# An RWKV layer with a gated MLP and expert lookup on eight cores: the down projection of the first ten hidden chunks moved to the first stage

### What does this kernel compute?

```python
xn = layernorm(x)                                   # x: (8, 2048, 1024) f32
# recurrent branch: token-shift mixes, three 1024x1024 projections, a scan, Wo
s = (sigmoid(xr @ Wr.T) * wkv(w, u, xk @ Wk.T, xv @ Wv.T)) @ Wo.T
# expert branch: product keys, top 8 of 16384 experts for each of 4 heads
q = xn @ Wq.T                                       # -> scores, indices (b, t, 4, 8)
w = silu(einsum('btd,bthkd->bthk', xn, down_embed[indices])) * softmax(scores)
experts = einsum('bthk,bthkd->btd', w, up_embed[indices])
# gated MLP, INTER = 4096
mlp = (silu(xn @ Wg.T) * (xn @ Wu.T)) @ Wd.T
out = x + s * silu(mlp + experts)
```

### What was edited?

The 16 pairs of hidden chunks are split. The first five pairs (10 chunks) are kept in SBUF for all 2048 tokens; when they are complete, 16 new "down" units in stage 1 (one for each tile of 128 tokens: 10 chunks by two halves, 20 matmuls of 512 columns) project them with ten chunks of `Wd` that are loaded in stage 1. ScalarE and VectorE each copy half of the result to bf16, and it is stored to HBM, 16 stores of 256 KB. The other 11 pairs stay in SBUF. Stage 1 has 144 units in place of 128, 4 or 5 a step, and the table casts are paced by unit. In stage 2 a tile's partial sum is loaded (256 KB, one buffer) and added by two matmuls with the identity; 22 chunks of the down projection are left for each tile, and 30 casting loads of `Wd` and `Wo`. The gather ring has 9 slots in place of 11, at other addresses, and no gather starts before the k, v and r projections end.

```diff
-RING = 4
 NCH = 2 * NEXP // 128
 NTAB = 6
-TAB0 = 40
-TAB_PAIR = 15
-NSLOT = 11
+NSLOT = 9
 NG = 32
-HALF = 10
 ND = 8
-
-
-A_RING = 0
-A_TOUT = A_RING + RING * 4096
-A_WK = A_TOUT + RING * 2048
+NPA = 5
+NICA = 2 * NPA
+NICB = NIC - NICA
...
-B_SLOT = [i * 4096 for i in range(6)] + [A_WV + 8192 + i * 4096 for i in range(4)] + [A_MIX - 4096]
-B_PD = A_WV + 6 * 4096
...
+B_SLOT = [A_WR + i * 4096 for i in range(NSLOT)]
+B_PD = A_WR + NSLOT * 4096
...
-    d_h1 = nc.dram_tensor("h1_scr", [NT, 128, 2 * HALF * 128], BF16, kind="Internal").ap()
+    d_ya = nc.dram_tensor("ya_scr", [NT, 128, D], BF16, kind="Internal").ap()
...
+    order = []
+    for i in range(4 * NPAIR):
+        order += [("mlp", i, 0), ("mlp", i, 1)]
+        if NPA * 4 - 3 <= i < NPA * 4 + NB:
+            k = i - (NPA * 4 - 3)
+            first = (0, 2, 4, 8, 8, 10, 12, 16)
+            order += [("down", t, 0) for t in range(first[k], first[k + 1] if k < 6 else 16)]
+    assert len(order) == 128 + NT and [x[1] for x in order if x[0] == "down"] == list(range(NT))
+    at = {x: n for n, x in enumerate(order)}
+    NUN = len(order)
...
+    def units(u):
+        return range(9 * u // 2, 9 * (u + 1) // 2)
...
-        e.wait_ge(pe_k, NU)
+        e.wait_ge(pe_q, 4 * NB)
         load_xt(0)
...
-        for pair in range(2, NPAIR + 1):
-            for _ in range(TAB0 if pair == 2 else TAB_PAIR):
-                if n < NCH:
-                    cast_tab(n)
-                    n += 1
-            if pair < NPAIR:
-                e.wait_ge(pe_u, 8 * (pair - 1))
-                for c in range(4 * pair, 4 * pair + 4):
-                    load_gu(c)
+        for pair in range(2, NPAIR):
+            end = at["mlp", 4 * (pair - 2) + 3, 1] + 1
+            while n < 2 + 83 * end // 45:
+                cast_tab(n)
+                n += 1
+            e.wait_ge(pe_u, end)
+            for c in range(4 * pair, 4 * pair + 4):
+                load_gu(c)
+            if pair == 3:
+                for c in range(NICA):
+                    e.dma_start(out=wda[c], in_=d_wd[c]).then_inc(ld_wda[c], 16)
...
-            if c == NIC:
+                e.wait_ge(pe_u, NUN)
+            if c == NICB:
...
-                if n == 6:
+                if n == 0:
...
-        def gu_unit(i, j):
-            pair, b = i // 4, i % 4
-            n = 2 * i + j
-            for s, ps, bank, done in ((0, ps_g, ac_sg, pe_g), (1, ps_u, dv_h1, pe_u)):
-                c = 4 * pair + 2 * j + s
-                e.wait_ge(ld_gu[c % 8], 16 * (c // 8 + 1))
-                if n >= 2:
-                    e.wait_ge(bank, n - 1)
-                unit(ps[n % 2], gu_w[c % 8], xn_rhs(b)).then_inc(done, 1)
+        def mlp_unit(n):
+            what, i, j = order[n]
+            if n >= 2:
+                e.wait_ge(ac_sg, n - 1)
+                e.wait_ge(dv_h1, n - 1)
+            if what == "mlp":
+                pair, b = i // 4, i % 4
+                for s, ps, done in ((0, ps_g, pe_g), (1, ps_u, pe_u)):
+                    c = 4 * pair + 2 * j + s
+                    e.wait_ge(ld_gu[c % 8], 16 * (c // 8 + 1))
+                    unit(ps[n % 2], gu_w[c % 8], xn_rhs(b)).then_inc(done, 1)
+                return
+            e.wait_ge(dv_h1, at["mlp", 4 * (NPA - 1) + i // 4, 1] + 1)
+            for s, ps, done in ((0, ps_g, pe_g), (1, ps_u, pe_u)):
+                for ic in range(NICA):
+                    if i == 0 and s == 0:
+                        e.wait_ge(ld_wda[ic], 16)
+                    mm = e.matmul(ps[n % 2], h1_tile(ic // 2, i, ic % 2), wda[ic][:, ts(s, 512)], start=(ic == 0),
+                                  stop=(ic == NICA - 1))
+                mm.then_inc(done, 1)
...
-                        if ic in (0, HALF):
-                            h = 2 * t + ic // HALF
-                            e.wait_ge(ld_h1[h % 3], 16 * (h // 3 + 1))
-                        if ic < 2 * HALF:
-                            lhsT = h1t[(2 * t + ic // HALF) % 3][:, ts(ic % HALF)]
-                        else:
-                            if ic == 2 * HALF and t == 0:
-                                e.wait_ge(dv_h1, 4 * NIC)
-                            lhsT = h1_pair(ic // 2, t // 4)[:, t % 4, ic % 2, :]
+                        if ic == 0:
+                            e.wait_ge(ld_ya, 16 * (t + 1))
+                            if t == 0:
+                                e.wait_ge(dv_h1, NUN)
+                            for n in range(2):
+                                mm = e.matmul(ps_e[t % 3][:, ts(n, 512)], c_identb[:], yat[:, ts(n, 512)],
+                                              start=(wd_tiles[w] == (w,)), stop=False)
+                            mm.then_inc(pe_ya, 1)
+                        lhsT = h1_tile(NPA + ic // 2, t, ic % 2)
...
         def hidden(n):
+            what, i, j = order[n]
             e.wait_ge(pe_u, n + 1)
+            if what == "down":
+                e.tensor_copy(out=ya_part(i, 1), in_=ps_u[n % 2]).then_inc(dv_h1, 1)
+                return
             e.wait_ge(ac_sg, n + 1)
-            e.tensor_tensor(out=h1_part(n), in0=h1_part(n), in1=ps_u[n % 2].rearrange("p (t n) -> p t n", t=4),
+            e.tensor_tensor(out=h1_part(i, j), in0=h1_part(i, j), in1=ps_u[n % 2].rearrange("p (t n) -> p t n", t=4),
                             op=ALU.mult).then_inc(dv_h1, 1)
...
         def gate(n):
-            pair, b = n // 8, n // 2 % 4
+            what, i, j = order[n]
+            if what == "down":
+                e.wait_ge(pe_u, n + 1)
+                e.activation(out=ya_part(i, 0), in_=ps_g[n % 2], func=AF.Copy).then_inc(ac_sg, 1)
+                return
...
-        def store_h1(i):
-            pair, b = i // 4, i % 4
-            if pair % 2 and pair < 10:
-                e.wait_ge(dv_h1, 2 * i + 2)
-                e.dma_start(out=d_h1[ts(b, 4), :, ts(pair // 2, 512)].rearrange("t p n -> p t n"),
-                            in_=h1s[b].rearrange("p t a n -> p t (a n)")).then_inc(st_h1[b], 16)
+        def store_ya(n):
+            if n >= 0 and order[n][0] == "down":
+                t = order[n][1]
+                e.wait_ge(ac_sg, n + 1)
+                e.wait_ge(dv_h1, n + 1)
+                e.dma_start(out=d_ya[t], in_=h_a[t // 4][:, t % 4, 0:8, :].rearrange("p c n -> p (c n)")
+                            ).then_inc(st_ya[t // 4], 16)
```

More of the change, by code:

```diff
@@ L27 @@
 NU = NB * KC
-RING = 4
 NCH = 2 * NEXP // 128
 NTAB = 6
-TAB0 = 40
-TAB_PAIR = 15
-NSLOT = 11
+NSLOT = 9
 NG = 32
-HALF = 10
 ND = 8
-A_RING = 0
-A_TOUT = A_RING + RING * 4096
-A_WK = A_TOUT + RING * 2048
+NPA = 5
+NICA = 2 * NPA
+NICB = NIC - NICA
+A_HA = 0
+A_WDA = A_HA + NB * 4 * NICA * 256
+A_WK = A_WDA + NICA * 2048
 A_WV = A_WK + 16384
@@ L46 @@
 A_XN = A_WQ + 8192
[L47 to L52, removed]
+A_GU = A_XN + KC * XS * 2
+A_ZB = A_GU + 16384
 A_Z2 = A_ZB + 2 * 2 * 516 * 4
@@ L57 @@
 A_KEYS = A_TK + 4096
-B_SLOT = [i * 4096 for i in range(6)] + [A_WV + 8192 + i * 4096 for i in range(4)] + [A_MIX - 4096]
-B_PD = A_WV + 6 * 4096
[L62 to L73, removed]
+B_RWT = A_WDA + 16384
+B_XNL = B_RWT + 2048
+B_SLOT = [A_WR + i * 4096 for i in range(NSLOT)]
+B_PD = A_WR + NSLOT * 4096
+B_XT = A_WQ
+B_WD = A_XN
+B_DG = B_WD + NICB * 2048
+B_YT = B_DG + 1024
+B_XT2 = B_YT + 2048
+B_OT = B_XT2 + 2 * 4096
+B_WO = B_OT + 4096
+assert B_XNL + 2048 <= A_WK and B_PD + 2 * 2048 <= A_WQ and A_WQ + 8192 <= A_XN and B_DG >= A_GU
+A_END = max(A_KEYS + 2048, B_WO + KC * 2048)
 def ts(i, n=128):
@@ L80, in build @@
 def build():
-    nc = bass.Bass("TRN2", target_bir_lowering=False, dynamic_dma_scratch_size=4096)
+    nc = bass.Bass("TRN2", target_bir_lowering=False, dynamic_dma_scratch_size=2048)
     d_x = nc.dram_tensor("x_nat", [T, D], F32, kind="ExternalInput").ap()
@@ L143, in u32 @@
         return ar_u[:, off // 4:off // 4 + n]
-    ring = [f32(A_RING + s * 4096, 1024) for s in range(RING)]
-    xin = ring + [f32(A_MIX + 8192 + i * 4096, 1024) for i in range(4)]
+    xin = [f32(A_WDA + i * 4096, 1024) for i in range(4)] + [f32(A_MIX + 8192 + i * 4096, 1024) for i in range(4)]
     x_at = (0, 1, 2, 3, 4, 5, 6, 7, 0, 1, 2, 3, 6, 7, 0, 1)
@@ L158, in build, with home @@
     gu_w = [b16(A_GU + i * 2048, 1024) for i in range(8)]
[L159 to L164, removed]
+    h_a = [b16(A_HA + b * NICA * 1024, 4 * NICA * 128).rearrange("p (t c n) -> p t c n", t=4, c=NICA)
+           for b in range(NB)]
+    wda = [b16(A_WDA + i * 2048, 1024) for i in range(NICA)]
+    late = [("k", 0), ("k", 1), ("v", 0), ("k", 2), ("v", 1), ("k", 3), ("v", 2), ("k", 4),
+            ("v", 3), ("k", 5), ("v", 4), ("k", 6), ("v", 5), ("k", 7), ("v", 6), ("v", 7)]
+    def home(pair, b):
+        if pair < 9:
+            return A_HA + (pair - NPA) * NICA * 1024 + b * 2048
+        if pair < 11:
+            return A_WDA + (pair - 9) * 8192 + b * 2048
+        if pair == 11:
+            return A_HA + b * NICA * 1024 + 8192
+        w, m = late[4 * (pair - 12) + b]
```

(132 more changed lines are left out.)

### Where does the old version spend its time?

How to read it: one execution, slowest core, us unless ns; L and a number is a source line. 1 busy time by engine, 2 the same in 40 slices (tenths; PEclk the granted TensorE clock), 3 DMA queues, 4 the chain that set the end, 5 groups by cost and what they waited for, 6 DMA issues and landing times.

```text
span 1856.8 us, 23272 instructions; the slowest of 8 cores (1835.4 to 1856.8 us)
## 1 busy us (share of the span) xinstructions
PE 1326.4 (71%) x5504; PEld 516.9 (28%) x5504; DVE 1224.0 (66%) x2827; ACT 801.5 (43%) x1602; POOL 794.2 (43%) x908
## 2 busy tenths in 40 slices
PE   1695789998898889981433576687666876667766
PEld 1342333433343334430000122232222322222222
DVE  6675376767675677762444577667766776677776
ACT  3643254545453554531333344444444444444444
POOL 5022122212122222214565466656666656566764
PEclk9998899999998999995555788988998989898898
DMA  9999999999999999999999999999999999999997
GB/s 232 171 115 134 124 128 139 124 145 124 142 129 143 119 118 117 118 135 212 269 264 265 290 322 327 318 323 322 324 322 319 324 321 321 325 318 327 326 326 265
DMA packets 163014, 426.52 MB, mean 230 GB/s; under 512 B 16704, under 2 KB 35136, under 8 KB 162880
## 3 DMA queue, kind: packets, MB, share of 16 engines
q0 software_dynamic: 129760, 370.47, 90.1%
q1 hardware_dynamic: 13968, 39.85, 6.4%
q10 hardware_dynamic: 19152, 14.70, 3.3%
HBM read 503.86 MB, written 90.18 MB: 320 GB/s over the span
## 4 chain that ended last, share of the span: by engine, by line
DMA 75%; issue 8%; PE 6%; POOL 4%; DVE 3%; another core or an unknown queue 2%; ACT 1%; DVEq 0%; POOLq 0%; ACTq 0%
DMA tabb<-upE 39%; DMA arena<-tabb,expi 35%; POOL arena L450 2%; PE ps_a L591 1%; DVE arena L926 1%; PE ps_a L615 1%; PE ps_b L615 1%; PE ps_d L615 1%; PE ps_b L591 1%; DVE arena L887 1%; DVE arena L905 1%; DVE arena L933 1%; PE ps_d L591 1%; ACT arena L1107 0%
## 5 line engine op out<-in xcount | busy, mean ns | idle before, releaser
L450 POOL DMA_INDIRECT arena<-tabb,expi x512 | 586.4, 1145 | 379.0 <-issue 110.2
L926 DVE SCALAR_TENSOR_TENSOR arena<-arena 128x1024 bf16<-128x1024 bf16 x256 | 313.7, 1225 | 209.1 <-DMA arena<-tabb,expi 208.0
L1107 ACT ACTIVATE arena<-arena 128x1024 bf16<-128x1024 bf16 x256 | 270.5, 1057 | 329.1 <-DVE arena L933 329.0
L470 PE MATMUL ps_b<-arena 128*128 128x512 bf16 x1024 | 257.0, 396 | 84.7 <-DMA arena<-wgS 75.0
L933 DVE TENSOR_TENSOR arena<-arena 128x1024 bf16<-128x1024 bf16 x256 | 176.6, 690 | 115.7 <-DMA arena<-tabb,expi 113.4
L615 PE MATMUL ps_a<-arena 128*128 128x512 bf16 x384 | 137.9, 448 | 160.1 <-DVE arena L887 159.9
L470 PE MATMUL ps_c<-arena 128*128 128x512 bf16 x1024 | 248.3, 385 | 1.4 <-DMA arena<-wuS 1.2
L829 DVE TENSOR_TENSOR arena<-arena,ps_c 128x512 bf16<-128x512 bf16 x128 | 86.0, 683 | 210.6 <-PE ps_c L470 153.4
L615 PE MATMUL ps_d<-arena 128*128 128x512 bf16 x320 | 117.2, 456 | 128.8 <-DVE arena L887 128.5
L391 POOL DMA_DIRECT2D tabb<-downE x128 | 66.5, 519 | 325.3 <-DMA tabb<-downE 309.8
L1112 ACT ACTIVATE wfin<-dots 128x1 f32<-128x1 f32 x512 | 101.1, 203 | 239.6 <-DVE arena L926 215.2
(11 more groups left out here) (107 smaller groups left out, 1535.2 us busy)
## 6 DMA issues: line engine op xcount, KB each, us to landing
tabb<-downE POOLq DMA_DIRECT2D x128, 256.0 KB, 16.8
tabb<-upE POOLq DMA_DIRECT2D x128, 256.0 KB, 17.1
arena<-x_nat SPq DMA_DIRECT2D x32, 512.0 KB, 10.2
h_scr<-arena ACTq DMA_DIRECT2D x20, 512.0 KB, 19.9
arena<-h_scr SPq DMA_DIRECT2D x32, 320.0 KB, 9.7
arena<-wgS POOLq DMA_DIRECT2D x32, 256.0 KB, 19.3
arena<-wuS POOLq DMA_DIRECT2D x32, 256.0 KB, 20.7
arena<-tabb,expi POOLq DMA_INDIRECT x512, 14.6
```

Of the source, the lines that this page charges most:

```text
L450: e.indirect_dma_start(out=gslot[n % NSLOT], out_offset=None, in_=d_tabb, in_offset=IndirectOffsetOnAxis(ap=expi[:, n:n + 1], axis=0)).the ...
L470: mm = e.matmul(out, w[:, ts(kc)], rhs(kc), start=(kc == 0), stop=(kc == KC - 1))
L926: e.scalar_tensor_tensor(out=gslot[slot][:, 0:1024], in0=gslot[slot][:, 0:1024], scalar=1.0, in1=xnl, op0=ALU.mult, op1=ALU.mult, accum_ou ...
L1107: e.activation(out=pdot[q % 2], in_=pdot[q % 2], func=AF.Copy, accum_out=dots[:, g:g + 1]).then_inc(ac_dots, 1)
```

### How long did it take before?

| what | value |
|---|---|
| time, median of 3 runs | 1847.95 us (1844.05 to 1849.23) |
| the profiled execution's own time | 1858.39 us |
| its span, slowest core (core 5) | 1856.8 us (all cores 1835.4 to 1856.8) |
| busy in the span | PE 1326.4 us, DVE 1224.0, ACT 801.5, POOL 794.2 |
| last table cast landed | 856.77 us from the start |
| first 780 us: PE busy in 200 to 300, 700 to 780 | 88.17 of 100 us, 80.00 of 80 us |
| mean granted TensorE clock of core 5 | 0.877 |
| bytes moved from 780 to 830, 930 to 1000, 1200 to 1400 us | 132, 264, 324 GB/s |

### Faster or slower?

Change in run time: -1.0%.

On the first chip the changed kernel takes 1829.85 us where the kernel before takes 1846.0: 16 us less by these medians; the ratio, with its interval, is 0.990 (0.986 to 0.993). Run once more on another chip, the ratio was 0.983 (0.974 to 0.992), 32 us by the medians (1873.0 and 1840.7 us). The profiled execution after took 1826.97 us (slowest core 1825.4); that of before, 1858.39 us, lay 12 us above its own median, so the slowest cores of these two traces, 31 us apart, overstate the gain.

A forecast was written before the change was run, and what follows sets the result against it. The prediction took both stages to be bound by the DMA engines. Stalls of +8, stage 2 DMA of -47 and slots of +6 summed to -33 us: 1815 us, range 1785 to 1852.

The forecast's parts named there:

- 80 us of added matmuls fill TensorE's waits for weights, and stage 1 ends with the casts: Stage 1, TensorE: 16 units of 20 matmuls, 0.25 us each, add 80 us, about its present waits; end near the casts' end.
- Stage 1 is even by DMA (28 us of loads added, 26 us of stores taken off), with 8 us of new stalls: Stage 1, DMA: ten Wd chunks add 28 us, stores falling from 10.5 to 4.2 MB remove 26; new stalls add 8.
- Ten casting loads fewer give 28 us: Stage 2, DMA: ten casting loads fewer at about 2.8 us each take 28 us off the path.
- 6.3 MB less give 19 us: Stage 2, DMA: 6.3 MB less to load, at 3.0 us per MB, takes 19 us off the path.
- Nine slots only shorten the queue, to 10.7 us of landing; 6 us allowed: Stage 2 gathers: if landing is mostly queueing, 9 slots cut it from 14.6 to 10.7 us, same rate; 6 us allowed.
- The loss forecast for slower: Stage 2 gathers: landing falls only to 12 us, 77 us more, kernel ends at about 1892 us; chance of slower 0.14.
- TensorE's fewer matmuls in stage 2 are off the path: Stage 2, TensorE: its fewer matmuls are not on the path; no gain was counted for them.
- +8 - 47 + 6 = -33 us: Whole kernel: 8 us of stage 1 stalls, 47 us off stage 2 DMA, 6 us allowed for nine slots.

### Why it became faster, and how the forecast held

The main cause: stage 2, about half of the kernel, goes at the pace of the DMA engines, and the change takes two things off them there, ten casting loads of `Wd` and 6.3 MB of plain loads, while what it adds to stage 1 fits beside the table casts that set its end. Each part was put back alone into the changed kernel: ten casting loads made the 129th gather come 17 us later, and 6.3 MB of plain loads made stage 2 29.5 us longer, with 349 gathers in 650 us in place of 360 on one core, at 318 and 319 GB/s and a DMA share of 0.98 both times.

Point by point:

- *80 us of added matmuls fill TensorE's waits for weights, and stage 1 ends with the casts.* Right. The wait for gate weights fell from 75.0 to 1.4 us, and the first gather is issued at 848.5 us where it was 849.2 (means of eight cores). With the added matmuls cut from 20 to 2 a unit the kernel took 1843.0 us against 1840.7: no gain.
- *Stage 1 is even by DMA (28 us of loads added, 26 us of stores taken off), with 8 us of new stalls.* Its end did not move, so the even balance held; the two terms were not measured apart. The 8 us did not come. The stall named, gate matmuls waiting for VectorE, does show (37.1 us in 17 waits), but the first gather is not later for it.
- *Ten casting loads fewer give 28 us.* This is the term that was mis-sized: 17 us when they were put back alone, 1.7 us each and not 2.8. The 2.8 us were a table cast's landing time over the six in flight. Weight loads and stores share that stream, and a cast ends in a write to HBM where these loads end in SBUF; which of the two makes the difference was not tried.
- *6.3 MB less give 19 us.* The mechanism is right, and so is the sum as far as the change shows it: 14.7 us from the 129th gather to the end, where 12 of the 16 tiles, so 14 us of the 19, were forecast. That the size fits so well may be luck: 6.3 MB put back in another form cost 24.6 us there and 4.9 us before.
- *Nine slots only shorten the queue, to 10.7 us of landing; 6 us allowed.* Right: landing fell from 14.6 to 10.0 us. With eleven slots put back it was 13.5 against 10.4 us, the 129th gather came 3 us sooner, and the rest was unchanged; the time, 1834.7 against 1840.7 us, leaves 0 to 6 us. The loss forecast for slower (landing of 12 us, 77 us more) did not come.
- *TensorE's fewer matmuls in stage 2 are off the path.* Not tried alone. With the bytes put back and these matmuls still gone the kernel was as slow as before the change (ratio 0.998, 0.994 to 1.003), so no gain of theirs shows.
- *Not forecast:* the load of the partial sum is issued, in program order, behind the store of a finished tile, and TensorE waits 14 to 21 us for it at three tiles. Issued earlier, the wait was gone and the gathers ended within 2 us of where they did: here a short stop of TensorE cost next to nothing.

The sum: forecast +8 - 47 + 6 = -33 us; read from the traces -0.7 in stage 1, -11.1 over the first 128 gathers, -14.7 behind them, -26.5 on the mean core, and -27 on the mean core of the other chip. The timed medians, of the slowest core, fell by 16 us on one chip (1846.0 to 1829.85) and by 32 us on the other (1873.0 to 1840.7), on either side of that. With the measured terms put in (no stalls, 17 us for the ten loads, 3 us for the slots, the 19 us as they were) the sum is -33 us once more: the errors, 11 us too much for the loads and 8 and 3 us too much for stalls and slots, cancel, which is luck. The 6 us from there to the mean core are not explained.

What stays open: the parts put back do not add up to the change. Put back, ten loads cost 17.1 us and 6.3 MB cost 29.5 us, 46.6 us together; the change took 25.8 us off between the first gather and the end, and the slots explain some 3 us of the rest. Over the first 128 gathers 17.1 and 4.9 us less 3 for the slots would be 19 us, and 11.1 came. Taking the plain loads away gave about 3 us per MB (14.7 us for the 4.7 MB of 12 tiles), putting 6.3 MB in another form (rows of 3 KB of another tensor, beside the partial sum's load) cost 29.5/6.3 = 4.7 us per MB. Why putting back costs more was not tried; it shows that the bytes are on the path, not that they are worth that much in the change.

The Trainium skill ("DMA: Bandwidth & Descriptors", section "Issuing engines are not separate DMA queues") says that DMAs issued by different engines run on the same 16 DMA engines and interleave. This case agrees: with 6.3 MB of loads issued by SyncE put back, GpSimd issued 349 gathers in 650 us in place of 360.

### What carries over to other kernels?

Where a stage keeps the DMA engines full, price a change by the transfers that it takes out of that stage, and look for another stage in which the engine that takes over the work is waiting anyway. Price a transfer by putting it alone into the stage that it leaves; a price from another stream was 1.6 times too high here (2.8 against 1.7 us). Take even that price as a rough one: here the parts put back one by one cost 46.6 us where the change gained 25.8. Before paying memory for ring slots, see whether landing time shrinks with their number: where it does, the slots only hold a queue.

### What did the runs show of the hardware?

- Two slots of the ring more made a gather land 3.1 us later (10.4 and 13.5 us) and left the pace nearly as it was: 3.1 us less over the first 128 gathers, 0.9 us more behind them.
- A casting load into SBUF (256 KB written) cost 1.7 us among gathers, ten of them 17.1 us. A table cast of the same size took 16.8 us to land with six in flight, from which the prediction's estimate of 2.8 us was worked out.
- With the DMA engines at a share of 0.98, 6.3 MB of plain loads more left the rate where it was (315 and 319 GB/s, means of eight cores) and took it from the gathers (345 in 650 us in place of 360).
- TensorE was busy 459.92 us of a 650 us stretch before and 431.67 after (core 6); its granted clock there was 0.89 to 0.91 on the eight cores before and 0.86 to 0.89 after, and the gathers came no slower.
